# Projection groups of six positions, gated products stored token by token

### What is the reference?

```python
x = x + layer0(_gn(x));  x = x + layer1(_gn(x))      # _gn: one mean and variance per channel

# each layer, on z = _gn(x):
zn  = layer_norm(z)                                  # over the 32 channels of a token
a   = sigmoid(zn @ W_ag + b_ag) * (zn @ W_ap + b_ap)
b   = sigmoid(zn @ W_bg + b_bg) * (zn @ W_bp + b_bp)
g   = sigmoid(zn @ W_g + b_g)
tri = einsum('ikc,jkc->ijc', a, b)                   # per channel, a 128 x 128 x 128 product
out = g * (layer_norm(tri) @ W_z + b_z)
```

### Which lines change?

A group is now three blocks of two positions in two banks (the positions of a block share a stationary tile; a bank holds 3 x 160 of its 512 columns), so a layer has 22 groups (20 of six positions and 2 of four) where it had 32. `ab` goes from [pair of values, position, 2] to [position, value], so a channel is read by the contraction with a step of 64 fp32 elements (256 bytes) where it was 2 elements (8 bytes). The order of the tokens in the arrays and in the constant of `center` goes with it; sizes of loads and stores stay.

```diff
-GP = 2 * PAIRS
-GROUPS = N // GP
+SLOTS = BANK // PROJ
+TRIPLES = -(-M // SLOTS)
+GROUPS = PG // PAIRS * TRIPLES
...
-def group_ps(g):
-    return range(GP * g, GP * (g + 1))
+def group_blocks(g):
+    first = SLOTS * (g // (PG // PAIRS))
+    return slice(first, min(first + SLOTS, M)), PAIRS * (g % (PG // PAIRS))
...
-        ab = sb("ab", [N, VALUES // 2, N, 2])
+        ab = sb("ab", [N, N, VALUES])
...
+        def projected(g):
+            m, _ = group_blocks(g)
+            banks = ps[:, pj_bank(g):pj_bank(g) + PAIRS, 0:PROJ * (m.stop - m.start)]
+            return banks.rearrange("q b (n w) -> q n b w", w=PROJ)
+        def gates_of(g):
+            m, at = group_blocks(g)
+            return sig[:, :, :].rearrange("q (m g) w -> q m g w", g=PG)[:, m, at:at + PAIRS]
...
-                for i, p in enumerate(group_ps(g)[::2]):
+                for i in range(m.stop - m.start):
...
-                            mm = nc.tensor.matmul(ps[:, pj_bank(g) + b, PJ_STEP * i:PJ_STEP * i + PROJ],
-                                                  zt[rows, p // 2, :], w[rows, L, :],
+                            mm = nc.tensor.matmul(ps[:, pj_bank(g) + b, PROJ * i:PROJ * (i + 1)],
+                                                  zt[rows, (PG * (m.start + i) + at) // 2, :], w[rows, L, :],
...
             def channel(c):
-                return ab[:, c // 2, :, c % 2]
+                return ab[:, :, c]
...
-                nc.scalar.activation(sig[:, p[0]:p[-1] + 1, :], src[:, :, 0:GATES], ACT.Sigmoid).then_inc(s_sig, 1)
+                nc.scalar.activation(gates_of(g), projected(g)[:, :, :, 0:GATES], ACT.Sigmoid).then_inc(s_sig, 1)
...
-                src = src[:, :, GATES:PROJ].rearrange("q p (v t) -> q v p t", t=2)
-                gate = sig[:, p[0]:p[-1] + 1, 0:VALUES].rearrange("q p (v t) -> q v p t", t=2)
-                nc.vector.tensor_tensor(ab[:, :, g::GROUPS, :], src, gate, ALU.mult).then_inc(s_ab, 1)
+                product = ab[:, :, :].rearrange("q (g m) v -> q m g v", g=PG)[:, m, at:at + PAIRS]
+                nc.vector.tensor_tensor(product, projected(g)[:, :, :, GATES:PROJ], gates_of(g)[:, :, :, 0:VALUES],
+                                        ALU.mult).then_inc(s_ab, 1)
```

More of the change, by code:

```diff
@@ L49 @@
 P1 = PG * B
-PJ_STEP = BANK // 2
 D_BUFS = 6
@@ L91 @@
 RAW = LAYERS * W_END + 3 * N
-ROWS = [GROUPS * (t % GP) + t // GP for t in range(N)]
-TOKEN_ORDER = (0, 2, 1, 3)
-def group_ps(g):
-    return range(GP * g, GP * (g + 1))
+ROWS = [M * (t % PG) + t // PG for t in range(N)]
+def group_blocks(g):
+    first = SLOTS * (g // (PG // PAIRS))
+    return slice(first, min(first + SLOTS, M)), PAIRS * (g % (PG // PAIRS))
 def pool_results(L, n):
@@ L120, in last_group @@
 def last_group(k):
-    return (P1 * (k + 1) - 1) // GP
+    return PG // PAIRS * ((B * (k + 1) - 1) // SLOTS + 1) - 1
 def build(nc, x, xc, weights, consts, out):
@@ L429, in project @@
             def project(L, g):
-                pe.wait_ge(s_zt[group_ps(g)[-1] // P1], 16 * (L + 1))
+                m, at = group_blocks(g)
+                pe.wait_ge(s_zt[(m.stop - 1) // B], 16 * (L + 1))
                 if g >= PJ_BUFS:
@@ L578, in gates @@
                 act.wait_ge(s_pj, GROUPS * L + g + 1)
-                p = group_ps(g)
-                src = ps[:, pj_bank(g):pj_bank(g) + PAIRS, :].rearrange("q n (b w) -> q (n b) w", w=PJ_STEP)
-                nc.scalar.activation(sig[:, p[0]:p[-1] + 1, :], src[:, :, 0:GATES], ACT.Sigmoid).then_inc(s_sig, 1)
+                nc.scalar.activation(gates_of(g), projected(g)[:, :, :, 0:GATES], ACT.Sigmoid).then_inc(s_sig, 1)
             def tri_copy(L, e):
@@ L815, in constants @@
     group, ch = row // C, row % C
-    same_group = group[:, None] == np.array(TOKEN_ORDER)[group][None, :]
+    same_group = group[:, None] == group[None, :]
     same_channel = ch[:, None] == ch[None, :]
```

### What does the profiler show before the change?

One profiled execution on the slowest core, in us unless ns is written; L12 is line 12 of the kernel. 1 busy time (PEld: TensorE's weight loads), 2 busy tenths in 40 slices (PEclk: granted clock), 3 DMA queues, 4 the chain that ended last, 5 costly groups with the idle time before them and its releaser, 6 DMA issues.

```text
span 131.0 us, 2986 instructions
## 1 busy us (share of the span) xinstructions
PE 105.8 (81%) x1116; PEld 94.1 (72%) x1116; DVE 100.0 (76%) x205; ACT 85.1 (65%) x180; POOL 94.9 (72%) x103
## 2 busy tenths in 40 slices
PE   0298999348996799899998799728999699799940
PEld 0177999227674799799986699615877599789930
DVE  0476589977997266969999769996799456869992
ACT  4011179999997986555555058999999985564400
POOL 4870897869999988368980296859999989638750
PEclk9999999985999999999999999975699999999999
DMA  4999700989778870000000000687987774002554
GB/s 106 300 313 361 293 0 12 209 184 125 149 136 165 155 151 16 0 5 0 0 0 5 0 0 0 138 183 163 154 163 130 144 135 90 3 0 85 197 203 160
DMA packets 21994, 15.17 MB, mean 116 GB/s; under 512 B 17595, under 2 KB 17851, under 8 KB 21980
## 3 DMA queue, kind: packets, MB, share of 16 engines
q1 hardware_dynamic: 20640, 10.69, 31.0%
q0 software_dynamic: 1152, 4.19, 17.1%
q10 hardware_dynamic: 188, 0.10, 0.4%
HBM read 4.50 MB, written 2.10 MB: 50 GB/s over the span
## 4 chain that ended last, share of the span: by engine, by line
DVE 37%; PE 29%; ACT 14%; issue 7%; POOL 6%; DMA 4%; SPq 1%; DVEq 0%; POOLq 0%
PE ps L441 9%; DVE ab L716 9%; DVE bn L672 5%; DVE ss L697 5%; PE ps L495 5%; POOL zt L348 5%; DVE ps L772 5%; PE ps L425 5%; DVE zn L706 5%; DMA xt<-in_xc 4%; PE ps L454 3%; ACT sig L581 3%; PE ps L482 2%; ACT hl L575 2%; DVE zt L730 2%
## 5 line engine op out<-in xcount | busy, mean ns | idle before, releaser
L441 PE MATMUL ps<-w_hi,zt 64*128 64x160 f16 x256 | 26.1, 251 | 7.9 <-DVE zn L706 4.8
L716 DVE TENSOR_TENSOR ab<-ps,sig 128x256 f32<-128x256 f32 x64 | 25.5, 425 | 4.9 <-ACT sig L581 4.2
L581 ACT ACTIVATE sig<-ps 128x384 f32<-128x384 f32 x64 | 26.5, 491 | 1.6 <-PE ps L441 1.3
L441 PE MATMUL ps<-w_lo,zt 64*128 64x160 f16 x256 | 26.6, 251 | 0.7 <-issue 0.7
L441 PEld LDWEIGHTS ps<-w_hi,zt 64*128 64x128 f16 x256 | 15.2, 102 | 15.1 <-issue 12.6
L355 POOL TENSOR_TENSOR zn<-sig,zt 128x512 f32<-128x512 f32 x16 | 16.5, 1048 | 8.6 <-DVE zt L762 6.7
L315 POOL TENSOR_TENSOR hl<-zn,hl 128x496 f16<-128x496 f32 x16 | 18.0, 1134 | 5.5 <-ACT hl L575 5.5
L324 POOL TENSOR_TENSOR xt<-sig,b_out 128x512 f32<-128x512 f32 x16 | 21.9, 1490 | 0.0
L454 PE MATMUL ps<-ab 128*128 128x128 f32 x128 | 15.6, 280 | 2.3 <-DVE ab L716 2.3
L310 POOL TENSOR_SCALAR y<-xt,gn_small 128x512 f32<-128x512 f32 x12 | 9.9, 837 | 10.4 <-DVE gn_small L687 10.4
L454 PEld LDWEIGHTS ps<-ab 128*128 128x128 f32 x128 | 15.2, 196 | 2.7 <-DVE ab L716 2.7
(11 more groups left out here) (70 smaller groups left out, 182.3 us busy)
## 6 DMA issues: line engine op xcount, KB each, us to landing
xa<-xt POOLq DMA_DIRECT2D x8, 512.0 KB, 5.0
xt<-in_xc SPq DMA_DIRECT2D x8, 256.0 KB, 5.8
xa<-in_x SPq DMA_DIRECT2D x8, 256.0 KB, 6.9
out<-xa SPq DMA_DIRECT2D x8, 256.0 KB, 2.0
zt<-hl SPq DMA_TRANSPOSE x16, 2.9
cst<-in_consts SPq DMA_DIRECT2D x1, 128.0 KB, 6.7
raw<-in_weights ACTq DMA_DIRECT2D x1, 100.0 KB
cst<-in_consts SPq DMA_DIRECT2D x1, 64.0 KB, 6.6
```

The source lines that it names most:

```text
L441: mm = nc.tensor.matmul(ps[:, pj_bank(g) + b, PJ_STEP * i:PJ_STEP * i + PROJ], zt[rows, p // 2, :], w[rows, L, :], start=(part == 0), stop ...
L581: nc.scalar.activation(sig[:, p[0]:p[-1] + 1, :], src[:, :, 0:GATES], ACT.Sigmoid).then_inc(s_sig, 1)
L716: nc.vector.tensor_tensor(ab[:, :, g::GROUPS, :], src, gate, ALU.mult).then_inc(s_ab, 1)
```

### What were the times without the change?

| what | before |
|---|---|
| time, median of 3 runs | 134.64 us (133.77 to 136.19) |
| the profiled execution, its own time | 132.87 us |
| its span (first to last instruction) | 131.0 us |
| mean granted TensorE clock in it | 0.961 |
| TensorE matmul busy | 105.8 us, 81% |
| VectorE busy | 100.0 us, 76% |
| GpSimd busy | 94.9 us, 72% |
| ScalarE busy | 85.1 us, 65% |
| the chain that ended last, by engine | DVE 37%, PE 29%, ACT 14%, issue 7%, POOL 6%, DMA 4% |

### What was predicted before the run?

The prediction took projection to be bound by VectorE, ScalarE and TensorE in step, with GpSimd's queue hiding most gain. Gains of 0.2 and 0.3 us, with no cost for the wide step, took 134.64 to 134.1 us (133.0 to 137.0).

### Faster or slower?

The kernel now needs 8.3% more time.

The changed kernel takes 144.1 us (median of 4 runs, 143.31 to 144.98), the kernel before 134.2 us beside it: a ratio of 1.0827, 95% interval 1.0771 to 1.0883. It is slower by about 9.9 us. The profiled execution's span is 141.4 us where it was 131.0, at a mean granted clock of 0.945 (before 0.961).

A forecast was written before the change was run, and what follows sets the result against it.

The forecast's parts named there:

- I expect no cost: Contraction's 256-byte reads, 80 matmuls a layer of about 122 ns each: the wide step was claimed to add nothing.
- The strongest other side: Contraction: wide step slows reads by half, 4.9 us a layer, about 1.9 hidden, so 140.5 us; over 2% slower 0.23.
- The projection's gain: Projection: larger groups save fixed cost, 12.6 to 10.6 us per layer on VectorE, held back to 1 to 1.5 us.
- GpSimd's queue would hide that gain: Before the closing sum: GpSimd's bias products and adds end independently of projection, leaving about 0.2 us in the first layer.
- the sum: Whole kernel: gains of 0.2 us in the first layer and 0.3 in the second, together 0.5 of 134.64 us.

### Why was the prediction wrong?

The forecast was 134.1 us (133.0 to 137.0), a small gain; the time was 144.1 us.

**The main cause.** TensorE reads each channel of the products with a step of 256 bytes, and fp32 matmuls that read so take 222 ns an instruction instead of 122, at a granted clock of 1.00. With the new layout alone, groups of four kept, the kernel took 1.105 times its time before, and the contraction's 64 matmuls 14.22 us instead of 7.81; with the changed kernel reading at 8 bytes the ratio fell from 1.083 to 1.012. 80 such instructions a layer at 0.1 us more are 8 us; the contraction's earlier start (1.2 to 1.3 us) and TensorE's idle time ahead of the closing sum that waits for GpSimd's adds (0.4 to 0.7 us) hide under 2 of them. The traces show 6.3 and 6.2 us more a layer from ScalarE's table load ahead of the gates to the closing sum.

**The step that failed: "I expect no cost".** That the contraction's step of 256 bytes would cost nothing was read off stationary loads (of the operand that is loaded ahead of the other) of `y` with a step of 128 bytes, 189 ns beside 196 for those of `ab`. Those loads belong to transposes (the rows name `y` and the identity together and don't tell which of them was loaded). Transposes don't pay: 114 ns an instruction at 128 bytes from the products' array too. Matmuls do, from `y` too: 220 ns an instruction at the same 128 bytes. The comparison was between two forms of work under one name in the profile. The counts in the trace of before told the forms apart: a 128 x 128 transpose is one instruction (64 for 2 layers of 32), an fp32 matmul of that size two (128 for 2 layers of 32 channels). That the moving side had no row was said; the stationary side was taken as shown, and with the wide step on one side alone, either side pays in full (221 and 220 ns at 256 bytes).

Before the change the step was 8 bytes, and in a run in which the step doubles from bank to bank that is the last one that is free: 118 ns an instruction at 8, 234 at 16, 221 at 256. The Trainium skill, page "Advanced Engine Details and Errata", section "SBUF Cachelines", says that SBUF is read in lines of 16 bytes and that an access needs at least two hits on a line for full pace; two fp32 values 8 bytes apart share such a line and two 16 bytes apart don't. The matmuls agree with that rule, with their rise between 8 and 16 bytes; the transposes' 114 ns at 128 bytes do not show it.

**The strongest other side was named, its size was not.** The prediction's way to a slower time was the same mechanism, with reads slowed by half and 140.5 us (its own terms, twice 3 us on 134.64, give 140.6). They slowed by 82% (122 to 222 ns): 8 us a layer and not 4.9. A time slower by over 2% was given a chance of 0.23.

**The projection's gain was right.** Forecast 1 to 1.5 us a layer from larger groups; the contraction starts 1.33 and 1.17 us sooner. A product of 384 elements takes 558 ns (forecast 552). The size is not the same in every trace: with the read at 8 bytes and all else as in the changed kernel, the start came 1.94 us sooner in the first layer and 0.20 in the second, there behind a projection with 5.1 us at a granted clock of 0.50.

**That GpSimd's queue would hide that gain was right in the first layer, the sum was not.** In the changed kernel with the read at 8 bytes the first closing sum came 0.29 us sooner (forecast 0.2), as the adds of GpSimd ended last. But the kernel was 1.2% slower than before, not 0.4% faster: TensorE, done early, idled 2.04 us, the granted clock behind it was 0.50 to 0.55, and the stretch to the next layer took 1.24 us more; the second layer's closing sum came 0.75 us later where 0.3 us of gain was forecast, as GpSimd had waited 0.77 us for a gate. The missed step is that the clock and GpSimd's waits were taken to stay as they were; what moved them wasn't tried. In the changed kernel as it is this doesn't occur: TensorE works through to the closing sum at a mean granted clock of 1.00 in the first layer and 0.90 in the second.

### What carries over to other kernels?

Look at the innermost step of each TensorE operand when a layout is changed for the sake of the engine that stores it: here fp32 matmuls read at full pace with a step of up to 8 bytes from one element to the next and took nearly twice as long from 16 bytes on, on either side. A row is evidence only for its own form: compare instructions per unit of work, and not only the name and the shape, and the granted clock of each stretch, before one row's time stands in for another's. A gain ahead of a wait that another engine ends isn't always merely lost: it lengthens the wait, and here, in one layer of two, the clock was lower behind it.

### What did the runs show of the hardware that was not expected?

- The cost of a step is a single rise between 8 and 16 bytes (118 to 234 ns an instruction) and flat from there to 256 bytes; 16 and 32 bytes are even a little slower (234 and 240 ns) than 64 to 256 (220 to 221 ns).
- Steps on both sides cost no more than on one: 222 ns with both, 221 and 220 with one. Why wasn't tried.
- The wide step takes as long at either level of the clock: the contraction took 14.22 us at a granted clock of 1.00 throughout, and 14.22 us with 3 us of it at 0.50. The closing sum's eight matmuls, which read neighbouring elements, took 1.00 us from their start to that of what follows at 1.00 and 1.72 us (215 ns an instruction) at 0.55. So at the lower clock little of the step's cost is left to see.
- fp32 transposes pay nothing at 128 bytes (114 ns an instruction), fp32 matmuls with the identity on the same operand 220 ns. Why wasn't settled.
- VectorE's product of the groups of six (384 elements) took 820 ns on the mean when its results lay 512 bytes apart, and 558 ns when 64 of them lay side by side.
